# Layer-1 attention in three f32r passes with split operands, in a two-layer transformer kernel

## The diff under test

Each float32 operand of the layer-1 attention is split in a high part, rounded to f32r, and a low part, the rest; a product is then three f32r matmuls (high x high, high x low, low x high). GpSimd splits queries, keys and values, group by group (scores of group 0 stay float32). Of the transposed probabilities ScalarE now writes the high part of every chunk, and DVE the low part of every chunk, as PSUM minus high part; in each DVE step the low parts stand ahead of the maximum. The split operands live in memory of earlier stages that is free by then.

```diff
@@ attention1: TensorE, scores and values
+                    if g and a == 0:
+                        pe.wait_ge(qk_lo_done, 2 * g)
                     for at in range(0, n, HALF):
                         to = min(at + HALF, n)
-                        pe.matmul(S[u % 2][:, at:to], qT[:, g, a, :, :].rearrange("p h i -> p (h i)"),
-                                  kT[:, g, at:to], start=True, stop=to != n)
+                        if g == 0:
+                            pe.matmul(S[u % 2][:, at:to], qT[:, g, a, :, :].rearrange("p h i -> p (h i)"),
+                                      kT[:, g, at:to], start=True, stop=to != n)
+                        else:
+                            q_hi, q_lo = (x[:, g % 2, a, :, :].rearrange("p h i -> p (h i)") for x in q_split)
+                            k_hi, k_lo = (x[:, g % 2, at:to] for x in k_split)
+                            three_pass(pe, S[u % 2][:, at:to], [(q_hi, q_lo, k_hi, k_lo)], stop=to != n)
@@ TensorE, transposes
-                            pe.wait_ge((x_act_done, x_dve_done)[m % 2], m // 2)
+                            pe.wait_ge(x_act_done, m - 1)
+                            pe.wait_ge(x_dve_done, m - 1)
@@ TensorE, attend
-                    pe.wait_ge(x_act_done, PER * (g + 1))
-                    pe.wait_ge(x_dve_done, PER * (g + 1))
+                    pe.wait_ge(x_act_done, first_chunk[QB * g + QB])
+                    pe.wait_ge(x_dve_done, first_chunk[QB * g + QB])
+                    pe.wait_ge(v_lo_done, g + 1)
...
-                        last = pe.matmul(O[:, a * P:QB * P], v[:, j, g * DH1:g * DH1 + DH1],
-                                         pT[g % 2][:, j, a:QB, :].rearrange("p a c -> p (a c)"),
-                                         start=j == 0, stop=j == NT - 1)
+                        v_hi, v_lo = split_g(g)["v"][1:]
+                        p_hi, p_lo = (x[:, j, a:QB, :].rearrange("p a c -> p (a c)") for x in pT[g % 2])
+                        last = three_pass(pe, O[:, a * P:QB * P], [(v_hi[:, j, :], v_lo[:, j, :], p_hi, p_lo)],
+                                          start=j == 0, stop=j == NT - 1, check=False)
@@ GpSimd, new
+            @block.gpsimd
+            def _(pool):
+                def split(part, hi_done, lo_done):
+                    src, hi, lo = part
+                    n = split_count[hi_done] = split_count.get(hi_done, 0) + 1
+                    pool.tensor_copy(hi, src).then_inc(hi_done, 1)
+                    pool.wait_ge(hi_done, n)
+                    pool.tensor_tensor(lo, src, f32(hi), ALU.subtract).then_inc(lo_done, 1)
+
+                split_count = {}
+                for g in range(KV1):
+                    if g:
+                        if g >= 3:
+                            pool.wait_ge(scores_ready, QB * (g - 1))
+                        split(split_g(g)["k"], qk_hi_done, qk_lo_done)
+                        split(split_g(g)["q"], qk_hi_done, qk_lo_done)
+                    if g >= 2:
+                        pool.wait_ge(o_ready, g - 1)
+                    split(split_g(g)["v"], v_hi_done, v_lo_done)
@@ ScalarE: every chunk, not every second one
-                        for m, to, bank in chunk_copies(u, 0):
+                        for m, hi, lo, bank in chunk_copies(u):
...
-                            act.activation(to, bank, ACT.Copy).then_inc(x_act_done, 1)
+                            act.activation(hi, bank, ACT.Copy).then_inc(x_act_done, 1)
@@ DVE
-                for step in range(UNITS + 3):
+                for step in range(UNITS + 4):
+                    if step >= 4:
+                        u = step - 4
+                        for m, hi, lo, bank in chunk_copies(u):
+                            dve.wait_ge(x_act_done, m + 1)
+                            dve.tensor_tensor(lo, bank, f32(hi), ALU.subtract).then_inc(x_dve_done, 1)
                     if step < UNITS:
                         u = step
                         dve.wait_ge(scores_ready, u + 1)
...
-                    if step >= 3:
-                        u = step - 3
-                        for m, to, bank in chunk_copies(u, 1):
-                            dve.wait_ge(x_ready, m + 1)
-                            if u // QB >= 2:
-                                dve.wait_ge(o_ready, u // QB - 1)
-                            dve.tensor_copy(to, bank).then_inc(x_dve_done, 1)
```

More of the change, by code:

```diff
@@ L1308, in _, with attention1 @@
                         rope(NT + n, q_bank[n], w1["rope_q"][:, :], j)
-def attention1(nc, x_tok, sel, kT, v, qT, gate, ident, ident_bf, mask, wo_dram, out):
+def attention1(nc, x_tok, sel, kT, v, qT, gate, zero, ident, ident_bf, mask, wo_dram, out, k_split, v_split, oT):
     UNITS = KV1 * QB
@@ L1322, in attention1 @@
         first_chunk.append(first_chunk[-1] + chunks(u))
-    PER = first_chunk[QB] // 2
     RP = 4
@@ L1330, in attention1 @@
         prob = s.sb("a1_prob", [P, RP, T], F32)
-        pT = [s.sb(f"a1_pT{b}", [P, NT, QB, P], F32) for b in range(2)]
-        oT = s.sb("a1_oT", [P, KV1 * GH1, P], F32)
+        pT = [[s.sb(f"a1_pT{b}_{n}", [P, NT, QB, P], F32R) for n in ("hi", "lo")] for b in range(2)]
+        q_split = [s.sb(f"a1_q_{n}", [P, 2, QB, GH1, P // QB], F32R) for n in ("hi", "lo")]
         neg_max = s.sb("a1_neg_max", [P, UNITS], F32)
@@ L1336, in attention1 @@
         x_own = s.sb("a1_x_own", [P, D], F32)
-        prod = s.sb("a1_prod", [P, D], F32)
         res = s.sb("a1_res", [P, D], F32)
@@ L1347, in attention1, with chunk_copies, split_g @@
         x_act_done, x_dve_done = s.sem("a1_x_act_done"), s.sem("a1_x_dve_done")
+        qk_hi_done, qk_lo_done = s.sem("a1_qk_hi_done"), s.sem("a1_qk_lo_done")
+        v_hi_done, v_lo_done = s.sem("a1_v_hi_done"), s.sem("a1_v_lo_done")
         o_ready, o_done, y_ready, end = s.sem("a1_o_ready"), s.sem("a1_o_done"), s.sem("a1_y_ready"), s.sem("a1_end")
-        def chunk_copies(u, odd):
+        def chunk_copies(u):
             for m in range(first_chunk[u], first_chunk[u + 1]):
[L1353 to L1356, removed]
+                j = 4 * (m - first_chunk[u])
+                n = min(4, blocks(u) - j)
+                hi, lo = (x[:, j:j + n, u % QB, :] for x in pT[u // QB % 2])
+                yield m, hi, lo, X[m % 2][:, 0:n * P].rearrange("p (a c) -> p a c", c=P)
+        def split_g(g):
+            vg = v[:, :, g * DH1:g * DH1 + DH1]
+            v_to = [x[:, g % 2, :].rearrange("p (t d) -> p t d", d=DH1) for x in v_split]
+            return {"k": (kT[:, g, :], k_split[0][:, g % 2, :], k_split[1][:, g % 2, :]),
+                    "q": (qT[:, g, :, :, :], q_split[0][:, g % 2, :, :, :], q_split[1][:, g % 2, :, :, :]),
+                    "v": (vg, v_to[0], v_to[1])}
         with nc.Block() as block:
@@ L1484, in _ @@
                                           None, ALU.mult).then_inc(norm_done, 1)
-                    if step >= 3:
-                        u = step - 3
-                        for m, to, bank in chunk_copies(u, 1):
-                            dve.wait_ge(x_ready, m + 1)
-                            if u // QB >= 2:
-                                dve.wait_ge(o_ready, u // QB - 1)
-                            dve.tensor_copy(to, bank).then_inc(x_dve_done, 1)
                 dve.wait_ge(y_ready, 1)
-                dve.tensor_tensor(prod[:, :], Y[:, 0:D], gate[:, :], ALU.mult).then_inc(end, 1)
+                dve.tensor_tensor(gate[:, :], Y[:, 0:D], gate[:, :], ALU.mult).then_inc(end, 1)
                 dve.wait_ge(end, 1)
                 dve.wait_ge(own_done, 1)
-                dve.tensor_tensor(res[:, :], prod[:, :], x_own[:, :], ALU.add).then_inc(end, 1)
+                dve.tensor_tensor(res[:, :], gate[:, :], x_own[:, :], ALU.add).then_inc(end, 1)
 def build(nc, a):
@@ L1630, in build @@
                               ident, small, kT1, v1, qT1, gate)
-            attention1(nc, x_tok, sel, kT1, v1, qT1, gate, ident, ident_bf, mask1, a["wo1"], a["out"])
+            attention1(nc, x_tok, sel, kT1, v1, qT1, gate, zero, ident, ident_bf, mask1, a["wo1"], a["out"],
+                       (wkv_hi, wkv_lo), (xn_hi, xn_lo), second[:, :].rearrange("p (h c) -> p h c", c=P))
 def build_program(shapes):
```

## The program it belongs to

```python
def _L1_attn_ref(x, Wq, Wk, Wv, Wo):
    q, k, v = ...                       # (1, 16, 1024, 128), (1, 4, 1024, 128) twice; rope on q and k
    qg = q.reshape(B, KVH, G, S, HD)
    scores = jnp.einsum('bkgqd,bksd->bkgqs', qg, k) * scale
    scores = scores + causal
    attn = jax.nn.softmax(scores, axis=-1)
    out = jnp.einsum('bkgqs,bksd->bkgqd', attn, v)
    out = out.reshape(B, H, S, HD).transpose(0, 2, 1, 3).reshape(B, S, H * HD)
    return out @ Wo
```

## Where the time went without the edit

| | |
|---|---|
| median of 3 executions | 415.0 us (414.97 to 418.27) |
| profiled execution, its own time | 414.18 us |
| profiled execution, span of the slowest core (core 1) | 412.6 us |
| spans of all cores | 408.3 to 412.6 us |
| mean granted clock of TensorE, by core | 0.934 to 0.953 of full speed |
| granted clock from 345 us to the end | 1.00 |
| busy over the span: TensorE / DVE / ScalarE / GpSimd | 87% / 59% / 45% / 18% |
| layer-1 attention, first matmul to end of span | 350.8 to 412.6 us |
| busy in it (350 to 413 us): GpSimd | none |

### Profiler output for the unedited kernel

One profiled execution on the slowest core, in us unless ns is written; L12 is line 12 of the kernel. 1 busy time (PEld: TensorE's weight loads), 2 busy tenths in 40 slices (PEclk: granted clock), 3 DMA queues, 4 the chain that ended last, 5 costly groups with the idle time before them and its releaser, 6 DMA issues. The chain is left out here.

```text
span 412.6 us, 7972 instructions; the slowest of 8 cores (408.3 to 412.6 us)
## 1 busy us (share of the span) xinstructions
PE 358.2 (87%) x2478; PEld 256.0 (62%) x2478; DVE 245.0 (59%) x474; ACT 187.7 (45%) x370; POOL 74.9 (18%) x111
## 2 busy tenths in 40 slices
PE   0387898899999999997869799999699999799996
PEld 0266697576466465462438588888588657356764
DVE  2779845994877878771015674467935432576540
ACT  0435664024766766668834333424233522454430
POOL 2267770000000000000000440202423112000000
PEclk9996998556999999999995989999989999999999
DMA  7800000000000000000008998000000000500000
GB/s 188 159 9 0 3 2 0 4 0 3 4 2 3 4 2 4 2 3 3 1 2 256 322 335 289 1 2 1 1 2 0 2 0 2 204 0 2 1 2 13
DMA packets 6296, 18.88 MB, mean 46 GB/s; under 512 B 1264, under 2 KB 3568, under 8 KB 5488
## 3 DMA queue, kind: packets, MB, share of 16 engines
q1 hardware_dynamic: 6256, 18.37, 14.7%
HBM read 18.11 MB, written 0.13 MB: 44 GB/s over the span
## 5 line engine op out<-in xcount | busy, mean ns | idle before, releaser
L654 DVE TENSOR_REDUCE a_part<-v_raw 128x4 f32<-128x512 f32 (+1 forms) x94 | 56.3, 633 | 10.8 <-PE v_raw L521 7.3
L609 ACT ACTIVATE a_prob<-v_raw 128x512 f32<-128x512 f32 (+1 forms) x89 | 46.1, 548 | 30.8 <-PE v_raw L543 22.5
L609 ACT ACTIVATE a_prob<-a_ring 128x512 f32<-128x512 f32 (+1 forms) x71 | 38.6, 569 | 21.8 <-PE a_ring L543 17.3
L654 DVE TENSOR_REDUCE a_part<-a_ring 128x4 f32<-128x512 f32 (+1 forms) x66 | 39.8, 627 | 13.6 <-PE a_ring L521 12.8
L513 PE MATMUL v_raw<-kz,qz 64*128 64x512 f32 (+3 forms) x113 | 44.8, 478 | 1.0 <-ACT vz L598 1.0
L563 PE MATMUL a_O<-a_prob,vz 128*32 128x512 f32 (+3 forms) x384 | 40.1, 505 | 3.8 <-ACT a_prob L609 3.7
L535 PE MATMUL v_raw<-qz,kz 64*128 64x512 f32 (+3 forms) x103 | 38.8, 431 | 1.4 <-DVE a_part L654 1.3
L513 PE MATMUL a_ring<-kz,qz 64*128 64x512 f32 (+3 forms) x79 | 32.3, 473 | 0.3 <-PEq L159 0.3
L535 PE MATMUL a_ring<-qz,kz 64*128 64x512 f32 (+3 forms) x89 | 32.3, 426 | 0.2 <-DVE a_part L654 0.2
L513 PEld LDWEIGHTS v_raw<-kz,qz 64*128 64x128 f32 x113 | 22.5, 222 | 16.0 <-issue 15.4
L1476 DVE TENSOR_REDUCE a_neg_max<-a_S 128x1 f32<-128x256 f32 (+3 forms) x16 | 13.2, 824 | 19.5 <-PE a_S L1378 19.5
(11 more groups left out here) (228 smaller groups left out, 948.8 us busy)
## 6 DMA issues: line engine op xcount, KB each, us to landing
wf<-in_wf SPq DMA_DIRECT2D x6, 384.0 KB, 6.4
wq<-in_wq SPq DMA_DIRECT2D x1, 2048.0 KB, 28.8
a_wo<-in_wo SPq DMA_DIRECT2D x1, 2048.0 KB, 8.7
wd<-in_wd SPq DMA_DIRECT2D x1, 1792.0 KB, 25.6
wg<-in_wg SPq DMA_DIRECT2D x1, 1760.0 KB, 16.2
wu<-in_wu SPq DMA_DIRECT2D x1, 1760.0 KB, 21.3
first<-in_x_tok SPq DMA_DIRECT2D x4, 256.0 KB, 5.9
x_tok<-in_wkv SPq DMA_DIRECT2D x1, 1024.0 KB, 12.1
```

The source lines that it names most:

```text
L609: act.activation(prob[:, n // HG % RING, hh, 0:w], bank_of(("E", n))[:, 0:w], ACT.Exp).then_inc(exp_done, 1)
L654: dve.tensor_reduce(part[:, c, g % 2, by_side(hh), slot:slot + w // P], bank_of(("S", step))[:, 0:w].rearrange("p (b x) -> p b x", x=P), AX.X,
```

## On the chip

Slower: a run takes 2.8% more time than it did.

The changed kernel takes 428.35 us (median of 4 executions, 426.71 to 428.43; before on the same chip 415.68). The ratio to the kernel before is 1.0284, 95% interval 1.0231 to 1.0337: slower by 2.8%, some 12 us.

The account below looks back on a forecast made before the run. The prediction took TensorE to pace the kernel before, and a serial DVE-ScalarE loop plus late GpSimd splits to bound the changed one. Loop 6, unit 4 2.5, unit 12 4.5, tail minus 2: 11 us more, 426 us, range 418 to 433.

Parts of the forecast that it names:

- Which matmuls pace the kernel before: Mid layer-1 attention, scores of unit 7 to 11: the chain is all matmuls, 12.73 us for four steps, 3.2 a step.
- TensorE gives up about 7 us, a quarter of its products: Layer-1 attention: three f32r passes save about a quarter on three groups' scores and all value products, about 7 of 30 us.
- A serial loop: maximum, exponential, high part, low part, next maximum: DVE and ScalarE wait on each other once a step: 3.4 us a step, 6 us more from unit 4 to 15.
- The scores of unit 4 come 2.5 us late: GpSimd's splits of values 0, keys 1 and queries 1 take about 12.6 us, delaying unit 4's scores some 2.5 us.
- Unit 12 waits 3 to 5 us for the keys behind the values: GpSimd queues keys and queries 3 behind values 2: 12.6 us for 7.7 us of steps, stalling unit 12 3 to 5 us.
- The tail gives back 2 us: Behind the last scores: 2 us of the 7 us that TensorE gives up lie there and shorten the time.
- The way to the other side that the prediction named: Loop overlaps more, GpSimd's copies are quick, TensorE stays the limit, 7 us come through: 408 us; faster by over 1%: 0.07.

## Afterwards

### Why the prediction was right in time and sign, and where its terms were off

The main cause of the slowdown: the three passes save TensorE little, and the work of splitting ties DVE, ScalarE and GpSimd to the pace of the layer-1 attention. On the slowest core the stage, from the start of DVE's first maximum to the start of its last instruction, went from 58.4 to 72.0 us (the one before is the same on every core). With all but the first splits of GpSimd taken out it was 63.7 us, so GpSimd's later work is 8.3 us of the 13.6; with the loop through ScalarE opened as well (its high parts ahead of the exponential) it was 57.1 us, so the loop is the other 6.6 us, against a gain of 1.3 us that the kernel without both has over the one before. The shares hold in this order only, as the two costs overlap: with all splits in place, the open loop alone took 2.4 us off the stage (median of the cores). The kernel was forecast at 426 us and measured at 428.35 (ratio 1.0284), slower, as forecast. That the time came out so near is in part luck: some terms of the sum were too large, one had the wrong sign, and others were missing.

- **Which matmuls pace the kernel before.** Said: units 7 to 11 take 12.73 us, from the start of one piece of the chain (377.27) to that of another (390.00). These two pieces are the scores of units 11 and 15; units 7 to 11 take 11.2 us. That was a misreading of the chain.
- **TensorE gives up about 7 us, a quarter of its products.** This step failed. A group's scores went from 4.30 us (0.43 + 0.86 + 1.29 + 1.72 in the chain) to about 3.49 (0.36 + 0.69 + 1.05 + 1.39), a fifth less. Its products with the values went from 4.33 (1.72 + 1.29 + 0.87 + 0.45) to 3.99 (1.62 + 1.04 + 0.71 + 0.62): three f32r matmuls of 128 columns cost more than the float32 one (0.62 us instead of 0.45 for two calls), and the products of 512 columns fell by 0.1 us only, where scores of 512 columns fell by 0.33 (1.72 to 1.39). Three groups of the scores and four of the products are 3.8 us, not 7.
- **A serial loop: maximum, exponential, high part, low part, next maximum.** The mechanism is shown: with GpSimd's later splits taken out, putting the high parts ahead of the exponential brought four steps from 12.64 down to 10.7 us. Its size was off: said 3.4 us a step and 6 us more than before from unit 4 to 15; without GpSimd's later work a step takes 3.16 us, and that stretch 34.6 us instead of 31.4, 3.2 us more. One thing that the sum of whole durations left out is that DVE starts its next instruction before the one ahead has ended (two low parts of 0.69 us take 1.29 together).
- **The scores of unit 4 come 2.5 us late.** Unit 4 came 1.3 us later against the first maximum. TensorE did wait 1.5 us for the queries, but its scores were done at 361.4, and the maximum began at 362.4, behind the low part of unit 0. That one waits for ScalarE's high part, behind an exponential, so this is the loop again. In the changed kernel a scaling held by GpSimd (1.4 us instead of 0.6) ends at the same moment as the high part, but it isn't the cause: without GpSimd's later splits the scaling took 0.62 us and unit 4 came just as late (10.1 us). With the loop open as well it came at 9.2 us, 0.45 us later than before. The high parts took 1.1 us by a copy, where the forecast had 2.1 by an addition; the three splits took 9.2 us, not 12.6.
- **Unit 12 waits 3 to 5 us for the keys behind the values.** Right in cause: with the keys and queries of group 3 split ahead of the values of group 2, the distance from unit 11 to 12 fell by 4.5 to 4.9 us, and the kernel took 423.01 us. The size is right by two errors that cancel: the forecast had 12.6 us of splits against 7.7 us of steps, and on core 0 the splits took 9.3 us, while TensorE stood ready for them 4.7 us after the output of group 0 (the splits began at 383.65, TensorE waited from 388.3 to 393.1).
- **The tail gives back 2 us.** This failed too, in sign: from the maximum of unit 15 to DVE's last instruction it took 0.8 us more (18.2 to 19.0). With the loop open and GpSimd's later splits gone it is still 18.8, and the chain there goes through the high and low part of the last chunks (0.61 + 0.70 us each time) before the product can start.
- **Not foreseen: GpSimd holds up DVE, and TensorE's clock falls after a wait.** The float32 kernel with the splits added, read by nobody, is slower by 0.85% (0.48 to 1.23%), 3.0 to 3.5 us of its stage. In the changed kernel the hold between units 4 and 7 is 1.3 us, and 1.7 to 1.9 on the four cores whose clock was at half for 6.8 us there; after the wait at unit 12 the granted clock was 0.50 for 3.4 us, and units 12 to 15 took 1.4 to 1.9 us longer than where neither the wait nor the lower clock was. These 2.7 to 3.8 us stood in for the 2.8 us by which the loop was overrated, and the tail's 2.8 us the other way outweighed the 1.2 us too many at unit 4.

The way to the other side that the prediction named, an open loop with TensorE as the limit at 408 us, isn't what happened, but the kernel with the loop open and GpSimd's later splits left out (later groups use the operands of the first again) shows its size: 413.16 us, ratio 0.9948. With all splits made, those keys first and the loop open, the kernel took 420.16 us (ratio 1.0138), so with the splits on GpSimd the three passes don't pay. Whether another engine could make the splits for less wasn't tried.

### What to carry to other kernels

Before you trade passes of TensorE for split operands, write down who makes the low parts and what each of them waits for: a loop that crosses three engines once a step is invisible in busy shares (DVE 60%, ScalarE 45%) and sets the pace all the same. Work given to an idle GpSimd isn't free: it delays what reads it in the order in which it is queued, and it holds DVE's SBUF-to-SBUF operations. An edit that frees one wait can be worth far less while others stand beside it (the open loop: 2.4 us of the stage alone, 3.1 with the wait at unit 12 gone, 6.6 without GpSimd's later splits), so try them together too, and look at the stage as well as the whole time, which didn't show the 2.4 us.

### What the runs showed of the hardware that I had not expected

- DVE's scaling from SBUF to SBUF waits for GpSimd's operation to end: 0.35 us became 2.2 us, ending within 0.2 us of GpSimd's subtraction, beside which it had started. The other way round, GpSimd's cast of 1,024 columns is 1.50 us instead of 1.04 where it starts inside a scaling. DVE's low part (PSUM and SBUF in, 0.69 us), its maximum and its copy from PSUM kept their lengths. The Trainium skill says in "SBUF — State Buffer", section "Who interferes with whom", that the two engines share a pair of ports as an exclusive lock held for the whole instruction, that tensor_scalar can take it in its 2-port modes, and that an operation of DVE with one SBUF input outside of them doesn't contend. By that rule the trace agrees, in both directions.
- At full clock, three f32r matmuls are 0.69 us for 512 moving columns (0.23 each), 0.35 for 256, and 0.31 for 128 (0.62 for two calls, 0.10 each): from 256 to 128 columns little is saved.
- After 4.8 us in which TensorE had nothing to do at unit 12, the granted clock was 0.50 (1.2 GHz) for 3.4 us on every core of the changed kernel, and for 6.8 us on seven of eight with the high parts first, with TensorE busy all the time.
